# Down products of 16 expert tiles in three passes of fp32r halves, with the low halves of the weights made on GpSimd

## What was changed

The 16 first tiles' down products are also made of fp32r halves in three passes (`down_first` for `down_expert`). ScalarE copies the down weights to one high buffer (`down_high`) in two parts, GpSimd subtracts it in place in the slot (`down_low`), and the hidden values get halves from ScalarE (`tile_high`) and VectorE (`tile_low`). ScalarE takes over the copy of the down product out of the accumulator (`out_first`) for tiles 0 to 14. The second half of the gate and up weights' high and low halves moves behind the new work of its engine. GpSimd makes the low halves of tile e+1 ahead of the scatter of tile e. Two semaphores are renamed or merged, and one small buffer moves; that part and the unchanged lines are left out here.

```diff
--- before.py
+++ after.py
@@ -247,9 +247,15 @@
         xg = at(8888, ROW)
         hmoe = at(9416, 3 * P)
         hmoeT = at(9800, 3, P)
+        hmoe_r = at_r(9800, 3, P), at_r(3968, 3, P)
+        e2_hi = at_r(7808, 2, D), at_r(31488, D)
+        e2_lo = [(at_r(A_W[i] + 2816, 2, D), at_r(A_W[i] + 2816 + 2 * D, D)) for i in range(NSLOT)]
+        land_d2 = [nc.alloc_sbuf_tensor_at(f"land_d{i}", [P, 3 * D], F32, offset=base + 4 * (A_W[i] + 2816))
+                   for i in range(NSLOT)]
+        e2_f = [(shaped(w[:, 0:2 * D], (2, D)), w[:, 2 * D:3 * D]) for w in land_d2]
         smoe = at(10184, EI)
         xgT = at(47616, KC, P)
-        xgT_r = at_r(47616, KC, P), at_r(31000, KC, P)
+        xgT_r = at_r(47616, KC, P), at_r(30960, KC, P)
         A_XR = 44288
         xr = [at(A_XR + i * ROW, ROW) for i in range(NSLOT)]
         yr = [at(A_XR + 4 * ROW + i * D, D) for i in range(2)]
...
@@ -544,9 +551,8 @@
                 sp.dma_start(xr[e % NSLOT], xs_dram[e * P:(e + 1) * P, :]).then_inc(up_ld[e % 2], 16)
 
             def load_down(e):
-                w = A_W[e % NSLOT] + 2816
-                sp.dma_start(at(w, 2, D), e2_in[e, 0:2 * P, :].rearrange("(c p) d -> p c d", p=P)).then_inc(dn_ld[e % 2], 16)
-                sp.dma_start(at(w + 2 * D, D, rows_=EI - 2 * P), e2_in[e, 2 * P:EI, :]).then_inc(dn_ld[e % 2], 16)
+                sp.dma_start(e2_f[e % NSLOT][0], e2_in[e, 0:2 * P, :].rearrange("(c p) d -> p c d", p=P)).then_inc(dn_ld[e % 2], 16)
+                sp.dma_start(e2_f[e % NSLOT][1][0:EI - 2 * P], e2_in[e, 2 * P:EI, :]).then_inc(dn_ld[e % 2], 16)
 
             load_up(0)
             load_up(1)
...
@@ -1173,15 +1179,22 @@
                                   arena[:, bass.ds(w + (k * 2 * EI + j * EI), EI)], start=k == 0, stop=k == KC - 1)
                 last.then_inc(gu_mm, 1)
 
+            def down_first(e):
+                pe.wait_ge(hx_sv, e + 1)
+                if e > 0:
+                    pe.wait_ge(d_sv, e)
+                pe.wait_ge(e2_low, 2 * e + 2)
+                lo = e2_lo[e % NSLOT]
+                for c, z in enumerate(E_CHUNKS):
+                    w = (e2_hi[0][:, c], lo[0][:, c]) if c < 2 else (e2_hi[1][0:z], lo[1][0:z])
+                    last = product(ps[:, 3, :], [([half[0:z, c, :] for half in hmoe_r], w)], begins=c == 0, ends=c == 2)
+                last.then_inc(d_mm, 1)
+
             def down_expert(n):
                 w = A_E + n % NSLOT * 4352
                 pe.wait_ge(hx_sv, n + 1)
-                if isinstance(n, int) and n < NE:
-                    pe.wait_ge(dn_ld[n % 2], 32 * (n // 2 + 1))
-                else:
-                    pe.wait_ge(w_landed, n * 2 + 2)
-                if not (isinstance(n, int) and n == 0):
-                    pe.wait_ge(d_sv, n)
+                pe.wait_ge(w_landed, n * 2 + 2)
+                pe.wait_ge(d_sv, n)
                 for c, z in enumerate(E_CHUNKS):
                     last = mm(ps[:, 3, :], hmoeT[0:z, c, :], arena[0:z, bass.ds(w + (2816 + c * D), D)],
                               start=c == 0, stop=c == 2)
...
@@ -1209,11 +1222,11 @@
                     rows_first(n + 1)
                 else:
                     rows_T(n + 1)
-                down_expert(n - 1)
+                down_first(n - 1)
                 hidden_T(n)
             up_expert(NE)
             rows_T(NE + 1)
-            down_expert(NE - 1)
+            down_first(NE - 1)
             hidden_T(NE)
             with pe.Fori(NE + 1, last1) as n:
                 up_expert(n)
...
@@ -1533,10 +1546,33 @@
                     act.wait_ge(gu_mm, e - 1)
                 elif e == 1:
                     act.wait_ge(scattered, 16 * 2 * NT)
-                for part in e13_part[e]:
-                    fn(part[0], part[2], ACT.Copy).then_inc(w_high, 1)
+                expert_high_half(e, 0)
+
+            def expert_high_half(e, i):
+                part = e13_part[e][i]
+                fn(part[0], part[2], ACT.Copy).then_inc(w_high, 1)
+
+            def down_high(e, i):
+                if i == 0:
+                    act.wait_ge(dn_ld[e % 2], 32 * (e // 2 + 1))
+                    if e > 0:
+                        act.wait_ge(d_mm, e)
+                    fn(e2_hi[0], e2_f[e % NSLOT][0], ACT.Copy).then_inc(e2_high, 1)
+                else:
+                    fn(e2_hi[1][0:EI - 2 * P], e2_f[e % NSLOT][1][0:EI - 2 * P], ACT.Copy).then_inc(e2_high, 1)
+
+            def tile_high(e):
+                act.wait_ge(hx_tr, e + 1)
+                fn(hmoe_r[0], ps[:, 7, 0:3 * P].rearrange("p (c t) -> p c t", c=3), ACT.Copy).then_inc(h_high, 1)
+
+            def out_first(e):
+                act.wait_ge(d_mm, e + 1)
+                if e >= 2:
+                    act.wait_ge(y_st, 16 * (e - 1))
+                fn(yr[e % 2], ps[:, 3, :], ACT.Copy).then_inc(d_sv, 1)
 
             expert_high(0)
+            expert_high_half(0, 1)
             act.wait_ge(tables_set, 1)
             last3, last2, last1, tiles = counts(act)
 
...
@@ -1567,14 +1603,28 @@
             act.wait_ge(h_low, MC + 5)
             fn(h4_kept[0:96], hsh[4][1][0:96, BEFORE * P:TOK].bitcast(F32), ACT.Copy).then_inc(h_high, 1)
             expert_high(1)
-            for n in range(NE - 1):
+            expert_high_half(1, 1)
+            act.wait_ge(y_mm, 3 * NT + BEFORE)
+            for n in range(NE):
                 silu_tile(n)
-                rows_high(n + 1)
+                if n + 1 < NE:
+                    rows_high(n + 1)
+                else:
+                    rows_save(n + 1)
+                    place(n + 2)
                 if n + 2 < NE:
                     expert_high(n + 2)
-            act.sem_inc(xs_rdy, NE)
-            place(NE)
-            with act.Fori(NE - 1, last2) as n:
+                down_high(n, 0)
+                tile_high(n)
+                down_high(n, 1)
+                if n + 2 < NE:
+                    expert_high_half(n + 2, 1)
+                if n >= 1:
+                    out_first(n - 1)
+                if n == NE - 2:
+                    act.sem_inc(xs_rdy, NE)
+                    place(NE)
+            with act.Fori(NE, last2) as n:
                 silu_tile(n)
                 rows_save(n + 1)
                 place(n + 2)
...
@@ -2078,9 +2128,18 @@
 
             def expert_low(e):
 
-                for i, part in enumerate(e13_part[e]):
-                    dve.wait_ge(w_high, nth("sh2") + 2 * e + i + 1)
-                    v.tensor_tensor(part[1], part[2], part[0].bitcast(F32), ALU.subtract).then_inc(w_low, 1)
+                for i in range(2):
+                    expert_low_half(e, i)
+
+            def expert_low_half(e, i):
+                part = e13_part[e][i]
+                dve.wait_ge(w_high, nth("sh2") + 2 * e + i + 1)
+                v.tensor_tensor(part[1], part[2], part[0].bitcast(F32), ALU.subtract).then_inc(w_low, 1)
+
+            def tile_low(e):
+                dve.wait_ge(h_high, MC + 10 + e)
+                v.tensor_tensor(hmoe_r[1], ps[:, 7, 0:3 * P].rearrange("p (c t) -> p c t", c=3),
+                                hmoe_r[0].bitcast(F32), ALU.subtract).then_inc(hx_sv, 1)
 
             expert_low(0)
 
...
@@ -2139,11 +2198,11 @@
                     row_ends(n + 1)
                 if n == 0:
                     shared_out(BEFORE - 1)
-                else:
-                    out_first(n - 1)
-                tile_hidden_save(n)
                 if n + 2 < NE:
-                    expert_low(n + 2)
+                    expert_low_half(n + 2, 0)
+                tile_low(n)
+                if n + 2 < NE:
+                    expert_low_half(n + 2, 1)
             tile_hidden(NE)
             row_ends(NE + 1)
             out_first(NE - 1)
...
@@ -2283,7 +2342,19 @@
                 pool.indirect_dma_start(y_dram, bass.IndirectOffsetOnAxis(to_row[:, 0:1], 0), yr[0], None
                                         ).then_inc(y_st, 16)
 
+            def down_low(e):
+                z = EI - 2 * P
+                pool.wait_ge(e2_high, 2 * e + 1)
+                nc.gpsimd.tensor_tensor(e2_lo[e % NSLOT][0], e2_f[e % NSLOT][0], e2_hi[0].bitcast(F32), ALU.subtract
+                                        ).then_inc(e2_low, 1)
+                pool.wait_ge(e2_high, 2 * e + 2)
+                nc.gpsimd.tensor_tensor(e2_lo[e % NSLOT][1][0:z], e2_f[e % NSLOT][1][0:z],
+                                        e2_hi[1][0:z].bitcast(F32), ALU.subtract).then_inc(e2_low, 1)
+
+            down_low(0)
             for e in range(NE):
+                if e + 1 < NE:
+                    down_low(e + 1)
                 scatter_first(e)
             with pool.Fori(NE, last1) as n:
                 scatter(n)
```

More of the change, by code:

```diff
@@ L294, in flamingo @@
         rows_ld = sem("rows_ld")
-        down_ld = sem("down_ld")
+        e2_high = sem("e2_high")
+        e2_low = sem("e2_low")
         w_high = sem("w_high")
@@ L509, in _ @@
             sp.wait_ge(ln_std, 2 * NT)
```

(4 more changed lines are left out.)

## The program it belongs to

```python
def _swiglu(t, wa, wb, wo):
    h = jax.nn.silu(t @ wa.T) * (t @ wb.T)
    return h @ wo.T
scores = jax.nn.softmax(t @ gate_w.T, axis=-1)
weights, indices = jax.lax.top_k(scores, TOP_K)          # TOP_K = 2
for e in range(N_EXPERTS):                               # 16
    w_e = jnp.sum(jnp.where(indices == e, weights, 0.0), axis=-1)
    y = y + _swiglu(t, w1[e], w3[e], w2[e]) * w_e[:, None]
z = _swiglu(t, sw1, sw3, sw2)
return (y + z).reshape(shape)
```

## The kernel as it stood

| what | value |
|---|---|
| time, median of 3 (lowest to highest) | 890.93 us (890.68 to 894.48) |
| the profiled execution's own time | 899.91 us |
| its span | 898.1 us |
| granted TensorE clock, mean | 0.997 |
| TensorE matmul busy | 874.7 us (97%) |
| VectorE busy | 486.0 us (54%) |
| ScalarE busy | 348.1 us (39%) |
| GpSimd busy | 149.7 us (17%) |
| scatters of finished tiles on the chain that ended last | 8% of the span |
| starts of two down products one tile apart (timeline) | 772.19 and 779.40 us |

### One profiled run, no edit

The page is one execution under the profiler, slowest core; times in us unless marked ns, Lnnn a source line. Parts: engine busy times, 40 slices in busy tenths (PEclk is TensorE's granted clock), DMA queues, the critical chain, the costliest instruction groups (busy, mean ns, idle before and its releaser), DMA issues.

```text
span 898.1 us, 15883 instructions
## 1 busy us (share of the span) xinstructions
PE 874.7 (97%) x6704; PEld 723.0 (81%) x6704; DVE 486.0 (54%) x782; ACT 348.1 (39%) x509; POOL 149.7 (17%) x148
## 2 busy tenths in 40 slices
PE   5999999999999999999999999999999999999797
PEld 5978888888888888778999888998898877777456
DVE  6555444445444546884344344746665577774225
ACT  5643333343333334654333211445542644442100
POOL 0023222222322223010100000022005122221110
PEclk9999999999999999999999999999999999999999
DMA  9011010101020102059700100244503799998807
GB/s 344 21 36 36 1 36 1 36 1 36 1 83 2 36 31 89 1 154 293 248 1 1 47 1 0 95 117 163 194 1 118 258 393 354 357 361 295 298 37 268
DMA packets 32167, 108.74 MB, mean 121 GB/s; under 512 B 3906, under 2 KB 5954, under 8 KB 28386
## 3 DMA queue, kind: packets, MB, share of 16 engines
q1 hardware_dynamic: 26562, 89.35, 28.8%
q0 software_dynamic: 4672, 16.82, 5.6%
q10 hardware_dynamic: 864, 1.57, 0.5%
HBM read 89.02 MB, written 18.71 MB: 120 GB/s over the span
## 4 chain that ended last, share of the span: by engine, by line
PE 76%; DMA 9%; issue 7%; DVE 5%; ACT 2%; DVEq 0%; ACTq 0%; POOLq 0%
PE ps L661 19%; PE ps L662 18%; PE ps L663 18%; DMA token_rows<-arena,to_row 8%; PE ps L745 3%; PE ps L760 2%; PE ps L979 2%; PE ps L978 2%; PE ps L980 2%; PE ps L1186 2%; PE ps L793 1%; PE ps L1172 1%; PE ps L732 1%; DMA arena<-token_rows 1%; PE ps L1012 1%
## 5 line engine op out<-in xcount | busy, mean ns | idle before, releaser
L661 PE MATMUL ps<-arena_r 128*125 128x512 f32 (+2 forms) x544 | 203.7, 375 | 3.6 <-DVE arena_r L1615 2.9
L662 PE MATMUL ps<-arena_r 128*125 128x512 f32 (+2 forms) x544 | 198.4, 365 | 0.0
L663 PE MATMUL ps<-arena_r 128*125 128x512 f32 (+2 forms) x544 | 198.0, 364 | 0.0
L661 PE MATMUL ps<-hT,arena_r 128*128 128x448 f32 (+1 forms) x368 | 136.2, 370 | 0.5 <-DVE hT L1645 0.3
L662 PE MATMUL ps<-hT,arena_r 128*128 128x448 f32 (+1 forms) x368 | 134.9, 367 | 0.0
L663 PE MATMUL ps<-hT,arena_r 128*128 128x448 f32 (+1 forms) x368 | 134.9, 367 | 0.0
L661 PEld LDWEIGHTS ps<-arena_r 128*125 128x125 f32 (+1 forms) x544 | 102.1, 188 | 20.7 <-DVE arena_r L1615 3.3
L663 PEld LDWEIGHTS ps<-arena_r 128*125 128x125 f32 (+1 forms) x544 | 102.0, 187 | 13.8
L662 PEld LDWEIGHTS ps<-arena_r 128*125 128x125 f32 (+1 forms) x544 | 102.1, 188 | 12.3
L1260 ACT ACTIVATE arena<-arena,mbias,mscale 125x448 f32<-125x448 f32 x96 | 66.2, 753 | 99.2 <-DVE arena L1721 99.2
L1721 DVE TENSOR_SCALAR arena<-ps 125x1344 f32<-125x1344 f32 x32 | 49.8, 1556 | 61.2 <-PE ps L745 61.2
(11 more groups left out here) (255 smaller groups left out, 1297.4 us busy)
## 6 DMA issues: line engine op xcount, KB each, us to landing
land_e<-in_e SPq DMA_DIRECT2D x16, 1408.0 KB, 7.6
arena<-in_e SPq DMA_DIRECT2D x21, 512.0 KB, 7.4
sorted_rows<-arena POOLq DMA_DIRECT2D x1, 7453.0 KB, 57.4
arena<-in_e SPq DMA_DIRECT2D x5, 1408.0 KB, 6.5
land_c<-in_ctx SPq DMA_DIRECT2D x8, 752.0 KB, 4.3
arena<-sorted_rows SPq DMA_DIRECT2D x21, 257.0 KB, 9.1
land_w<-in_gu SPq DMA_DIRECT2D x8, 512.0 KB, 16.2
arena<-in_e SPq DMA_DIRECT2D x21, 192.0 KB, 8.7
```

The costliest lines, as they stand in the source:

```text
L661: mm(into, a[0], w[0], start=begins and i == 0, stop=False)
L662: mm(into, a[0], w[1], start=False, stop=False)
L663: last = mm(into, a[1], w[0], start=False, stop=ends and i == len(operands) - 1)
```

## Expected

The prediction took the chain of scatters, each waiting for the one before, as the bound: a later first scatter, then 7.6 to 7.85 us a tile, puts the sixteenth 1 to 5 us later, tail unchanged: 894.5 us, between 888.5 and 901.

## Timing with the edit

Run time went up by 2.8%.

With the change the kernel takes 918.12 us (median of 4, 916.57 to 919.48) against 892.7 us before (median of 4, three of them from 890.68 to 894.48 and one at 3950.24; 19 later executions have a median of 892.75): ratio 1.0283, 95% interval 1.026 to 1.0307. It is slower by about 25 us, where 894.5 us were forecast.

The account below looks back on a forecast made before the run.

Parts of the forecast that it names:

- The three passes bring nothing in time: Routed stage, down products: nine steps for six save 0.45 us a tile, 7 us only if TensorE alone set the pace.
- TensorE isn't the bound: Routed stage: scatters of finished tiles, 7.85 us a tile, hold the chain of waits; TensorE takes about 7.2 us a tile.
- The new loop through the one high copy of the down weights: First tiles: high copy waits for the previous down product, then copy, two GpSimd subtractions and product: 7.4 to 7.6 us.
- ScalarE's 6.3 and VectorE's 5.6 us a tile fit under the loop: First tiles: estimated work of both engines a tile, claimed to fit under the new loop of 7.4 to 7.6 us.
- Scatters keep the pace of before: First 16 tiles: scatter 0 moves to about 731, then 7.6 to 7.85 us apart; the sixteenth 1 to 5 us later.
- The range: Whole kernel time: expected between 888.5 and 901 us around 894.5 us.

## Review

### Why the prediction was wrong

**The main cause.** GpSimd's subtractions came to lie in the chain from one tile's down product to the next, and VectorE's own subtractions of weights block GpSimd while they run. With GpSimd's subtractions cut to one column the kernel took 892.46 us, as before the change (892.7); with VectorE's cut instead, and GpSimd's whole, 895.82 us. The changed kernel takes 918.12. So 22.3 of the 25.4 us are the collision of VectorE with GpSimd and what follows from it, and the last 3 us go with GpSimd's own work: undisturbed, a tile still takes 7.37 us instead of 7.21.

**The three passes bring nothing in time: right. TensorE isn't the bound: half right.** Nine steps for six save 0.48 us a tile where TensorE isn't held (6.73 against 7.21 us), as forecast (0.45). With GpSimd's subtractions cut to one column the time was still that of before, and with the product cut to a single pass besides it was 899.15 us and not the 870 that a TensorE bound would give; the DMA engines stood at a share of 1.03 there, and scatters about 7.5 us apart. But in the kernel before, TensorE was busy for 15.00 of 15 us and the tiles came 7.21 us apart, at its own pace; the next bound lies just below, and 1.3 us came back over 14 tiles (99.70 against 100.99).

**The new loop through the one high copy of the down weights: right in its form, wrong in its length.** The forecast was 7.4 to 7.6 us a tile; it is 8.76. By terms: the ScalarE copy 1.07 (forecast 1.04), the larger GpSimd subtraction 2.4 (2.8), the smaller 2.65 (1.4), the product with the step to the next copy 2.43 (2.1), handovers 0.2. The smaller subtraction is the term that was mis-sized. Its price was taken from seven GpSimd instructions on 512 words with a mean of 1.40 us (1.28 to 1.73, median 1.29), and undisturbed it takes 1.27 us; but VectorE's subtraction beside it adds 1.4. With VectorE's subtractions cut to one column a tile took 7.37 us and the kernel 895.82 us, 1.3 us from the 894.5 predicted. That closeness is in part luck: the larger subtraction was priced 0.4 us too high and the product 0.3 too low, and in six of eleven of those tiles the high copy waited last for its load and not for the product. Spread over the tiles: the loss of 24.3 us from tile 1 to tile 15 is 4.0 in the first interval (11.22 instead of 7.21 us), 3.1 in one interval of 10.32 us in which the product ran in part at half the TensorE clock (steps of 0.43 instead of 0.24 us), and 12 times 1.44 on average.

**"ScalarE's 6.3 and VectorE's 5.6 us a tile fit under the loop": the step that failed.** By busy time it holds: ScalarE was busy for 9.78 and VectorE for 9.83 of 15 us, about 5.7 us a tile each. But an engine with time to spare isn't harmless: the prediction put the effect of VectorE on GpSimd's instructions at nothing, and it is 1.4 us a tile. In the timeline of the changed kernel VectorE's subtraction of gate and up weights runs from 764.80 to 766.59 and GpSimd's smaller one begins at 765.05: wait till 766.59, then 1.27 us of work, gives 767.86; it ended at 767.72. The Trainium skill states this rule ("SBUF — State Buffer", section "Who interferes with whom"): a VectorE instruction with two inputs in SBUF contends with a GpSimd instruction that reads SBUF, and the port pair that they share is an exclusive lock. By that rule, the trace agrees, VectorE's subtraction with one input from the accumulator (0.56 us) should cost nothing, and the GpSimd subtraction that it falls into took its usual 2.42 us.

**Scatters keep the pace of before: wrong.** They were forecast 7.6 to 7.85 us apart and as the chain that sets the end, the sixteenth at 845 to 849 us. They started 8.76 us apart (776.88 and 785.64), following the loop, the sixteenth at 860.93, and only one of the first 16 waited for the one before, against 14 before the change. The first started at 733.1 us instead of the forecast 731, since subtractions of the first two tiles were blocked as well (3.02 and 2.65 us for the first tile) and the first product ran mostly at half the clock. The trace from which the chain of scatters was read is of an execution about 7 us above the median, and 7.0 us of it are TensorE's wait of 5.03 us for the sixteenth scatter and the slow steps behind it; that this chain holds the end in a usual execution isn't shown.

**The range.** Its upper end, 901 us, held only if no engine slows another. With a term of 1.4 us open in each tile, it should have reached 917 (894.5 and 16 times 1.4).

### What to carry to other kernels

Before work is moved to GpSimd, look at what VectorE does in the same microseconds: here its subtractions with both inputs in SBUF blocked GpSimd until they ended. So price the moved work at its undisturbed time plus the length of what it may meet. Moving the collision to another place gave back 12.2 of the 25.4 us here. A wait can close a loop through the program order of a third engine, so a second buffer needs every engine on the way checked: here it gave 7.4 us of the 13 expected. And a busy TensorE doesn't make a shorter matmul pay: with the DMA engines at a share of 1.0 and scatters that wait for one another, 0.48 us less a tile gave back 0.09.

### What the runs showed of the hardware

- VectorE's subtraction in SBUF also holds up GpSimd's issue of an indirect DMA. Over the 16 scatters of the first tiles the issue took 987, 2363 and 2401 ns (shortest, median, longest) in the changed kernel, and 986, 1002 and 1007 ns with VectorE's subtractions cut to one column. At 768.13 it began beside a subtraction that ended at 769.63 and took 2.38 us: 1.50 of waiting and 0.9 of work.
- In the kernel with the copies in the order of before and a second buffer for the high copy, after 2.00 us without a matmul the steps of the next product showed 0.63 us instead of 0.40, and nine of them took 3.72 instead of 2.18 us, so that a wait of 2 us cost 3.5; the granted clock of 755 to 765 was 0.83, which mixes the full and the half level. This came back in about every second tile. In the changed kernel the clock stayed full after an idle time of 1.79 us (product at 767.87) and of 1.80 (at 785.38), but after 1.81 us (at 794.15) it fell within the product, so these idle times alone don't tell the cases apart. First the last of the nine steps of the product at 794.15, then the window of the other:

```profile
796.51 0.63 PE L669 MATMUL ps<-arena_r 96*128 96x512 f32 x1
```

```profile
755.00:765.00 10.00, 8.00 (x38) 6.87 (x37) 5.50 (x7) 5.89 (x8) 9.42 (x8) 0.83 0.88 313
```
